# Quarter sums of w1 and w2 made in every pass instead of read back from a copy in DRAM

## The edit

The copy `wc` is gone. Every pass loads the 32 f32 units of w1 and w2 and VectorE makes their quarter sums one step ahead of their use. Four rooms of four sums take turns. Beside this: the first pair of each layer does M6 before the end of M2, whose last block (six blocks from the second layer on) waits for the last input block; M1 of the second pair comes one product later; a third tile holds residuals on the way; the last 64-token group of the values puts its two column halves into the two halves of one PSUM bank, by `tile_position`; and some gates and sums of VectorE and ScalarE change places.

```diff
 def _units(t):
     return ([("v", i) for i in range(4)] + [("qk", i) for i in range(8)]
-            + [("b", i) for i in range(32)] * (t == 0) + [("c", i) for i in range(56)] * (t > 0)
+            + [("b", i) for i in range(32)]
...
-        return [(0, "M1"), (0, "M7"), (0, "M2"), (0, "M6"), (1, "M1"), (0, "M5"), (0, "M3"), (0, "M4")]
+        return [(0, "M1"), (0, "M7"), (0, "M6"), (0, "M2"), (0, "M5"), (1, "M1"), (0, "M3"), (0, "M4")]
...
-    rest = (smb[:, 0:TM], t1b[:, :].bitcast(F32))
+    rest = (smb[:, 0:TM], t1b[:, :].bitcast(F32), antb[:, :].bitcast(F32))
...
-                if t == 0 and u[0] == "L" and u[3] == "A22":
-                    q = PBASE[u[1]] + u[2]
-                    if not 7 <= q <= 10:
-                        q = 3 * (q if q < 7 else q - 4)
-                        for i in range(q, q + 3):
-                            quarter(i)
...
-            for u in range(32):
-                store_blocks(u)
...
+                if gs == 64:
+                    pe.wait_ge(*loaded(t, ("v", 2)))
+                    pe.wait_ge(*loaded(t, ("v", 3)))
+                    for k in range(CH):
+                        for c in range(2):
+                            mm = pe.matmul(out=PS[64 * c:64 * c + 64, 4 + n % 3, 0:512],
+                                           lhsT=zw[J_][:, k, off:off + gs],
+                                           rhs=raw[:, slot_of(t, ("v", 2 * c + k // 4)),
+                                                   (k % 4) * 512:(k % 4 + 1) * 512],
+                                           start=(k == 0), stop=(k == CH - 1), tile_position=(0, 64 * c),
+                                           skip_group_check=True)
...
-                if s >= 4 and t == 0:
+                if s >= 4:
                     u = ("b", 2 * (s - 4) + w)
...
-                elif s >= 4:
-                    at = BLOCK_AT[s, w, m]
-                    if at % 4 == 0:
-                        pe.wait_ge(*loaded(t, ("c", at // 4)))
-                    wt = raw[:, slot_of(t, ("c", at // 4)), 512 * (at % 4):512 * (at % 4 + 1)]
...
+            def first_four(t, L):
+
+                part = 10 if L else 15
...
+                chain(t, L, 0, "M2", w2, 0, part)
+                pe.wait_ge(done, before("11", 15))
+                chain(t, L, 0, "M1", w1, 15, 16).then_inc(p_m, 1)
+                product(t, L, 0, "M7")
+                product(t, L, 0, "M6")
+                pe.wait_ge(done, before("21", 15))
+                chain(t, L, 0, "M2", w2, part, 16).then_inc(p_m, 1)
...
+            def block_sum_of(t, st, w, i):
+
+                u = 2 * (st - 4) + w
+                n = 128 * t + 4 * u
...
+                if i == 0:
+                    v.wait_ge(*loaded(t, ("b", u)))
+                    if st >= 6:
+                        v.wait_ge(p_s, s_at(t, st - 2, w, "M3"))
+                    elif t:
+                        v.wait_ge(ps[st + 1], 16 * t)
+                elif i >= 2:
+                    v.wait_ge(d_wc, n + (1, 3)[i - 2])
...
+                v.tensor_tensor(out=out, in0=a, in1=b, op=op).then_inc(d_wc, 1)
...
                     if j:
                         step_21(t, s - 1, 0)
                         step_21(t, s - 1, 1)
-                        gate(t, j - 1, "21")
+                        block_sum_of(t, s, 1, 3)
+                        gate(t, j - 1, "12")
+                        if j < 15:
+                            gate(t, j - 1, "21")
                     step_11(t, s, 0)
                     step_11(t, s, 1)
+                    if j == 15:
+                        gate(t, j - 1, "21")
                     gate(t, j, "11")
-                    if t == 0 and j < 15:
-                        block_sums(s + 1, 0)
+                    if j < 15:
+                        for i in range(4):
+                            block_sum_of(t, s + 1, 0, i)
...
+                    if j < 14:
+                        for i in range(3):
+                            block_sum_of(t, s + 1, 1, i)
+                    elif j == 15:
+                        gate(t, j, "12")
```

More of the change, by code:

```diff
@@ L27, with _values @@
 GBASE = [sum(len(g) for g in GROUPS[:t]) for t in range(NT)]
-VBASE = [2 * b for b in GBASE]
+def _values(t):
+    n, last = len(GROUPS[t]), GROUPS[t][-1][1] == 64
+    return [(0, g) for g in range(n)] + [(1, g) for g in range(n - last)]
+V_SEQ = [_values(t) for t in range(NT)]
+VBASE = [sum(len(V_SEQ[i]) for i in range(t)) for t in range(NT + 1)]
 NRAW = 6
@@ L102 @@
 N_BASE = [2 * STEPS * t for t in range(NT)]
-BLOCKS = [x for x in S_SEQ if x[0] >= 4]
-BLOCK_AT = {x: i for i, x in enumerate(BLOCKS)}
 HBLK = ((0, 4), (4, 6), (6, 10), (10, 14), (14, 16))
@@ L162, in build_nc @@
     smb = sb("smb", [P, 1024], F32)
-    ant = sb("ant", [P, 1024], BF16)
+    antb = sb("ant", [P, 4 * HM], BF16)
+    ant = antb[:, 0:1024]
     raw = sb("raw", [P, NRAW, 2048], BF16)
@@ L231, in build_nc @@
         a_si, d_h0 = sem("a_si"), sem("d_h0")
-        d_wc, wq = sem("d_wc"), sem("wq")
-        sw = [sem("sw%d" % i) for i in range(4)]
+        d_wc = sem("d_wc")
         p_sc, d_mk, d_mx, d_sb, a_ex, d_sm, d_rc, d_nm, d_tr, p_av, d_ao = (
@@ L283, in ngr, with sum_room, block_sum @@
             return len(GROUPS[t])
[L285 to L301, removed]
+        def sum_room(s, m):
+            return 2 * ((s + 1) % 2) + (m in ("M5", "M3"))
+        def block_sum(s, w, m):
+            o = 512 * (w + 2 * (m in ("M7", "M3")))
+            r = sum_room(s, m)
+            if r == 0:
+                return smb[:, :].bitcast(BF16)[:, o:o + 512]
+            if r == 1:
+                return zl[:, o:o + 512]
+            if r == 2:
+                return wsf[:, 6144 + o:6656 + o]
+            return zl[:, 2048 + o:2560 + o] if o < 1024 else ant[:, o - 1024:o - 512]
         def u_buf(s, w):
@@ L309, in x_buf @@
         def x_buf(w):
-            return fb[:, 6 + w, :]
+            return fb[:, 6, :] if w else Xb[:, :]
         @block.gpsimd
@@ L325, in slot_free @@
                 if kind == "v":
-                    g.wait_ge(p_v, VBASE[t] + ngr(t) * (i // 2 + 1))
+                    g.wait_ge(p_v, VBASE[t + 1] if i >= 2 else VBASE[t] + ngr(t))
                 elif kind == "qk":
@@ L359, in source @@
                 return wts[{"v": U_V, "qk": U_QK, "b": U_B, "pj": U_PJ}[kind] + i, :, :]
[L361 to L368, removed]
             for n, (t, u) in enumerate(UNITS):
@@ L372, in _ @@
                     slot_free(*UNITS[n - NRAW])
[L373 to L378, removed]
-                g.dma_start(out=raw[:, n % NRAW, :], in_=source(u)).then_inc(wl[n % NRAW], 16)
-                if t == 0 and u[0] == "L" and u[3] == "A22":
-                    q = PBASE[u[1]] + u[2]
-                    if not 7 <= q <= 10:
-                        q = 3 * (q if q < 7 else q - 4)
-                        for i in range(q, q + 3):
-                            quarter(i)
+                if n in (2, 3):
+                    g.wait_ge(x0[n + 2], 16)
+                g.dma_start(out=raw[:, n % NRAW, :], in_=source(u)).then_inc(wl[n % NRAW], 16)
                 if u[0] == "pj":
@@ L389, in _ @@
                         g.dma_start(out=wpj[:, i, :], in_=wts[U_PJ + 1 + i, :, :]).then_inc(kl[i], 16)
-                if n == 1:
+                if n == 3:
                     for j in range(8):
@@ L412, in load_res @@
                     s.wait_ge(d_tr, GBASE[t] + ngr(t))
-                else:
-                    s.wait_ge(ps[oc - 2], 16 * (t + 1))
-                s.dma_start(out=rest[oc % 2][:, 0:TOKS[t]], in_=feat(xf_in, t, oc)).then_inc(rl[oc], 16)
+                elif oc == 2:
+                    s.wait_ge(p_av, GBASE[t] + ngr(t))
+                else:
+                    s.wait_ge(ps[oc - 3], 16 * (t + 1))
+                s.dma_start(out=rest[oc % 3][:, 0:TOKS[t]], in_=feat(xf_in, t, oc)).then_inc(rl[oc], 16)
             def store_part(t, oc):
                 s.wait_ge(d_pj, 16 * t + 2 * (oc + 1))
-                s.dma_start(out=feat(part_d, t, oc), in_=rest[oc % 2][:, 0:TOKS[t]]).then_inc(ps[oc], 16)
+                s.dma_start(out=feat(part_d, t, oc), in_=rest[oc % 3][:, 0:TOKS[t]]).then_inc(ps[oc], 16)
             def load_part(t, oc):
@@ L446, in _ @@
                 load_res(t, 1)
+                load_res(t, 2)
                 for oc in range(8):
                     store_part(t, oc)
-                    if oc < 6:
-                        load_res(t, oc + 2)
+                    if oc < 5:
+                        load_res(t, oc + 3)
                 m0 = NM * t + 7 * PBASE[2]
@@ L504, in values @@
             def values(t, n):
-                c, g = divmod(n, ngr(t))
+                c, g = V_SEQ[t][n]
                 off, gs = GROUPS[t][g]
@@ L515, in values @@
                     pe.wait_ge(a_v, VBASE[t] + n - 2)
[L516 to L519, removed]
+                if gs == 64:
[9 more added lines that the diff above has]
```

(111 more changed lines are left out.)

32 lines of the change are left out of this document (6 added, 26 removed).

## What the kernel has to compute

```python
xn = layernorm(x)                                   # x: 16 x 2048 x 1024, f32
q, k, v = split(xn @ Wqkv.T + bqkv)                 # 16 heads of 64
attn = softmax(mask + q @ k.T / 8) @ v
h = silu(xn @ w1.T * s1) * (xn @ w2.T * s2)         # 1024 -> 4096
h = gelu(h @ h1.T * sh1)                            # 4096 -> 4096
h = gelu(h @ h2.T * sh2)                            # 4096 -> 4096
out = x + attn @ Wproj.T + bproj + h @ w3.T * s3    # 4096 -> 1024
```

## Where the time went without the edit

| what | value |
|---|---|
| time, three runs | 4844.53, 5125.26, 5529.88 us |
| the profiled execution: time, span | 4842.19 us, 4840.6 us |
| spans of the 8 cores | 4822.8 to 4840.6 us, granted clock 0.997 to 0.999 |
| TensorE busy | 4759.0 us, 98% of the span |
| VectorE, ScalarE busy | 2491.2 us (51%), 1453.4 us (30%) |
| values (L517), share of the chain of waits | 2.5%, 24.62 us for 14 groups in pass 1 |
| loads of f32 units, loads from the copy | 817 and 224, 512 KB each |
| DRAM-to-DRAM copies of quarters | 96, 128 KB each |
| one 128x2048 bf16 weight sum of VectorE (L929) | 1219 ns |
| pass 0; each later pass | 972 us; 966.5 us |

### Its profile

One profiled execution on the slowest core, in us unless ns is written; L12 is line 12 of the kernel. 1 busy time (PEld: TensorE's weight loads), 2 busy tenths in 40 slices (PEclk: granted clock), 3 DMA queues, 4 the chain that ended last, 5 costly groups with the idle time before them and its releaser, 6 DMA issues.

```text
span 4840.6 us, 83917 instructions; the slowest of 8 cores (4822.8 to 4840.6 us)
## 1 busy us (share of the span) xinstructions
PE 4759.0 (98%) x29264; PEld 2668.7 (55%) x29264; DVE 2491.2 (51%) x3381; ACT 1453.4 (30%) x2547; POOL 616.0 (13%) x1170
## 2 busy tenths in 40 slices
PE   8999999999999999999999999999999999999999
PEld 4455556555555555555555555555555555555555
DVE  5774433556744336577343365773433657734334
ACT  5431122154311222543112225431222254312211
POOL 1021121111111111111111111111111111111110
PEclk9999999999999999999999999999999999999999
DMA  8998889966575558565755585657555856575556
GB/s 154 199 138 162 136 130 140 167 169 178 105 159 108 110 105 166 158 178 104 159 108 107 105 167 159 178 105 160 107 105 105 174 155 174 106 161 105 105 105 140
DMA packets 212805, 672.44 MB, mean 139 GB/s; under 512 B 23856, under 2 KB 52656, under 8 KB 212400
## 3 DMA queue, kind: packets, MB, share of 16 engines
q0 software_dynamic: 166144, 566.31, 60.5%
q1 hardware_dynamic: 46112, 100.68, 7.4%
q10 hardware_dynamic: 144, 0.09, 0.0%
HBM read 1065.44 MB, written 62.91 MB: 233 GB/s over the span
## 4 chain that ended last, share of the span: by engine, by line
PE 92%; DMA 4%; DVE 1%; issue 1%; ACT 0%; SPq 0%; DVEq 0%; POOL 0%; ACTq 0%; POOLq 0%
PE PS L646 70%; PE PS L597 18%; PE PS L517 2%; DMA raw<-wts 2%; PE PS L739 2%; DMA wc<-zL 1%; DMA part<-t 0%; DMA wc<-wsum 0%; DMA zB<-x 0%; PE PS L499 0%; PE PS L699 0%; DVE wsum L929 0%; PE PS L719 0%; DMA t<-xf 0%; DMA part<-smb 0%
## 5 line engine op out<-in xcount | busy, mean ns | idle before, releaser
L379 POOL DMA_DIRECT2D raw<-wts x817 | 435.2, 535 | 3616.4 <-PE PS L646 2967.4
L964 DVE TENSOR_TENSOR Vb<-PS,Vb 128x416 f32<-128x416 f32 (+1 forms) x180 | 105.3, 585 | 1034.8 <-ACT Vb L1393 1021.7
L929 DVE TENSOR_TENSOR wsum<-raw 128x2048 bf16<-128x2048 bf16 x360 | 426.9, 1219 | 61.1 <-DMA raw<-wts 57.7
L597 PE MATMUL PS<-zG,raw 128*128 128x416 bf16 (+1 forms) x2336 | 445.1, 338 | 1.5 <-DVE wsum L858 0.7
L597 PE MATMUL PS<-zJ,raw 128*128 128x416 bf16 (+1 forms) x2112 | 415.1, 337 | 4.4 <-ACT wsum L1315 4.1
L1393 ACT ACTIVATE Vb<-PS 128x416 f32<-128x416 f32 (+1 forms) x180 | 92.3, 513 | 909.1 <-PE PS L646 897.7
L597 PEld LDWEIGHTS PS<-zG,raw 128*128 128x128 bf16 x2336 | 227.7, 98 | 184.4 <-issue 5.8
L646 PE MATMUL PS<-zB,wsum 128*128 128x416 bf16 (+1 forms) x1600 | 293.4, 336 | 8.0 <-ACT Vb L1393 8.0
L646 PE MATMUL PS<-zG,raw 128*128 128x416 bf16 (+1 forms) x1600 | 296.5, 338 | 4.5 <-DMA raw<-wts 4.5
L597 PEld LDWEIGHTS PS<-zJ,raw 128*128 128x128 bf16 x2112 | 205.7, 98 | 168.1 <-issue 9.5
L646 PE MATMUL PS<-zC,wsum 128*128 128x416 bf16 (+1 forms) x1600 | 293.6, 336 | 4.6 <-DVE Ub L971 4.4
(11 more groups left out here) (213 smaller groups left out, 6916.7 us busy)
## 6 DMA issues: line engine op xcount, KB each, us to landing
raw<-wts POOLq DMA_DIRECT2D x817, 512.0 KB, 9.0
raw<-wc POOLq DMA_DIRECT2D x224, 512.0 KB, 4.5
wc<-wts POOLq DMA_DIRECT2D x96, 128.0 KB, 13.8
zK<-x SPq DMA_DIRECT2D x24, 512.0 KB, 9.0
zK<-wts POOLq DMA_DIRECT2D x15, 512.0 KB, 20.3
smb<-xf SPq DMA_DIRECT2D x16, 416.0 KB, 4.9
t<-xf SPq DMA_DIRECT2D x16, 416.0 KB, 6.8
part<-smb SPq DMA_DIRECT2D x16, 416.0 KB, 6.8
```

Of the source, the lines that this page charges most:

```text
L379: g.dma_start(out=raw[:, n % NRAW, :], in_=source(u)).then_inc(wl[n % NRAW], 16)
L597: mm = pe.matmul(out=PS[:, bank, 0:Th], lhsT=wt[:, k * P:(k + 1) * P], rhs=rhs, start=(m in OPENS and k == 0), stop=(k == 3), skip_group_c ...
L929: v.tensor_tensor(out=wsum[:, WS_SLOT[name], :], in0=a, in1=b, op=op).then_inc(d_ws, 1)
L964: v.tensor_tensor(out=Vb[:, 0:Th], in0=PS[:, 3, 0:Th], in1=Vb[:, 0:Th], op=ALU.add).then_inc(d_22, 1)
```

## On the chip

Change in run time: -1.1%.

| | before | after |
|---|---|---|
| median of all runs | 4988.15 us (4 runs) | 4932.77 us (4 runs) |
| lowest run | 4844.53 us | 4795.04 us |
| the profiled execution: time, span | 4842.19, 4840.6 us | 4795.04, 4793.5 us |

The ratio of after to before is 0.9892, with a 95% interval of 0.985 to 0.9935: 1% faster. In some executions of either kernel one die runs at a lower granted clock (the medians hold such ones); the ratio and all that follows leave them out. The forecast was 4838 us, 4 us under the time before, in a range of 4795 to 4890. The kernel got 47 us faster instead, to the lower edge of that range: 1% is within the band of 2%, but a gain of this size was not foreseen.

The account below looks back on a forecast made before the run. TensorE was taken to bound the late w1/w2 steps, with VectorE becoming their bound after the change. 4842 us plus 29 for late sums minus about 33 of savings gave 4838 us, range 4795 to 4890.

Parts of the forecast that it names:

- The late sums: w1/w2 steps, passes 1 to 4: quarter sums bring VectorE to 10.3 us per step against TensorE's 9.86, costing 29 us.
- gaps in VectorE's order: Strongest way to slower: gaps as in pass 0 make each later step 11.4 us, adding 98 us, time 4920 us.
- Pass 0: First pass, without the copy: 10 us less in 16 steps, 13 us back after them, about 3 us later.
- The steps: Pass 0's 16 steps: without stores to the copy, VectorE's own 9.9 us instead of 10.53 each, 10 us less.
- The start of h1 and the projection: Pass 0, 247 to 607 us: DRAM copies and the wait for residual tiles go, 13 us back.
- The w3 stage: Late in pass 0: covered only by about 3 us more gained later in the pass.
- The loads: Weight loads in passes 1 to 4: no trouble, two units per step, as many as the layers take per equal time.
- The 64-token group: Values stage: one column pair takes away one of 14 groups, 1.8 us, in four passes 7 us.
- The first pair's order: First pair of each layer: its new order is worth 1 us a pass at most.

## Review

### Why the prediction was wrong: VectorE's bill was too high and pass 0's gain too low

The main cause of the gain is that nothing is written to the copy any more in pass 0, which went from 972.4 to 932.3 us. With the copy written again in the changed kernel, and all else kept, pass 0 took 36.6 of these 40.1 us back. The late passes, which took over the work of the sums, paid little for it, because VectorE's new order just lets it keep up with TensorE.

**The late sums: 29 us forecast, about 4 us measured net, 8.6 us for the sums alone.** The prediction said that eight more sums per step make VectorE need 10.3 us where TensorE needs 9.86. The late steps went only from 157.3 to 158.3 us a pass. The step that failed is the adding up of durations. A VectorE sum lasts 0.42 us in the trace, but the next one starts after 0.34 us, an add of 0.58 after 0.50, a gate of 0.65 after 0.57. Over the some 18 instructions of a step that takes 1.4 us away. Left out on the other side were the waits for ScalarE within a step, twice 0.40 us, and 0.18 us for a sum that reads the sum just before it. With the sums doubled, so that VectorE was the bound, a step took 11.83 us, from which 9.1 us follow for the real work and 9.8 with the sums for the next layer: just inside TensorE's 9.84. With the late sums left out altogether the late steps fell by 2.1 us a pass, 8.6 us in four; against the kernel before, the steps took 3.8 us more, since the rest of the change made them a little faster.

**That this fits is the order's doing.** The prediction named gaps in VectorE's order as the way to a slower kernel, with 11.4 us per step, and gave the order itself no value. With the old order put back and all else of the change kept, the kernel took 4836.6 and 4838.3 us, where the kernel before takes 4833.8 and 4835.1 on the same chip: the late steps lost 7.9 us a pass, those of pass 0 8.0 us, and nothing of the gain was left. The old order has a third wait of 0.40 us per step on ScalarE and a sum that stalls on the one before it. So the danger was real, and 32 us in size rather than 98. With the old order the late steps took 166.2 us against 157.3 before the change, 36 us in four passes; that the forecast's 29 us comes near this is luck, as durations counted too long and waits left out nearly cancel.

**Pass 0: 26 us forecast, 40 us measured.** The steps gave 18 us, not 10. With the writing of the copy alone taken out of the old kernel they fell from 158.5 to 148.5 us; the other 8 us are the order (148.5 us again with the old order in the changed kernel, 140.4 with the new one). The prediction took 9.9 us a step for VectorE's own pace and so saw only one of the two. The start of h1 and the projection gave 12.3 us against 13 forecast. The projection's 5.5 us of it are not the copy's: with only the copy taken out of the old kernel the projection took 173.6 us (171.4 before). The w3 stage gave 9.6 us against 3: the copies of quarters from DRAM to DRAM went on to the end of pass 0, the DMA share was 0.98 there and TensorE idle for 10 of 69 us; without the copies the stage took 59.5 us, and put back into the changed kernel 71.0. This term was mis-sized, and the rows that the prediction read ended at 607 us. Of the 40 us 8 to 10 are clock: TensorE's granted clock stood at 1.2 GHz for 27.2 us of pass 0 before, each time after idle time of TensorE, and for 6.8 us after.

**Right.** The loads are no trouble (DMA share 0.59 in the late steps, 0.60 before). The 64-token group saves 1.9 us a pass, 1.8 forecast. The first pair's order was not tried alone; what is left of a late pass besides values and steps fell by 0.8 us, which fits 1 us a pass at most. The traffic and waits of the copy cost pass 0 its time: taken out of the old kernel they gave 24.9 us, put back into the changed one they cost 36.6 us. How that splits between full DMA engines and VectorE's waits for stored rooms was not tried apart; in 84 to 252 us VectorE's waits for stores were 8.7 us before, 14.0 with the copy put back and none without it. The third residual tile seems to give most of the projection's 5.5 us (170.1 us with two tiles, 165.9 with three); this is not settled, since that stretch varies by 7 us among kernels that are alike in it.

**The balance.** Pass 0 gave 40.1 us. In the late passes the values gave 7.8 us, the steps took back 3.8, and the rest of the passes gave the remaining 3.0: 47.1 us in all, 1.0% of 4840.6. Against the forecast of 4838 us, 25 us are the late sums, 14 us pass 0, 1 us the values and 3 us the rest of the late passes, which the forecast's sum left at nothing.

### What to carry to other kernels

To see whether an engine has room for more work, take the distance from start to start of its instructions out of the timeline and add the waits within one period; the sum of durations overstates short instructions, and the busy share hides the waits. Where the remaining room is some tenths of a microsecond, as here, the order of the instructions on the engine can decide: here it was worth as much as the whole gain. When background traffic is removed, follow it to its last issue: here it was paid in the steps, the first pairs and w3, with some clock on top.

### What the runs showed of the hardware

- VectorE instructions overlap their neighbours by about 0.08 us: 128x512 bf16 sums last 0.42 us and start 0.34 us apart, 128x416 f32 adds out of PSUM 0.58 and 0.50.
- A VectorE gate that needs what ScalarE makes of the first of the two adds just ahead of it kept VectorE idle for 0.40 us even where VectorE was the late one.
- Two matmuls with 64 columns of weights each, into the two column halves of the array, run at once: 16 of them took 1.85 us, eight such without a partner 1.76.
- Stores of 128 KB took 42% of the DMA engines for 15.2 MB in 150 us, in 16674 packets. Loads of 512 KB beside them landed in 11.8 us before and 11.5 with the copy put back, and in 7.4 to 8.3 us in the kernels without the stores.
- TensorE's granted clock was at 0.50 (1.2 GHz) for 27.2 us of pass 0 before and 6.8 after, each time right behind idle time of TensorE.
